# Second layer's heads: value products of 112 columns, taken in turns with the next group's score products

**Trace summary.** The page is one execution under the profiler, slowest core; times in us unless marked ns, Lnnn a source line. Parts: engine busy times, 40 slices in busy tenths (PEclk is TensorE's granted clock), DMA queues, the critical chain, the costliest instruction groups (busy, mean ns, idle before and its releaser), DMA issues.

```text
span 576.9 us, 9772 instructions
## 1 busy us (share of the span) xinstructions
PE 522.3 (91%) x3430; PEld 496.0 (86%) x3430; DVE 379.8 (66%) x934; ACT 255.8 (44%) x531; POOL 226.3 (39%) x186
## 2 busy tenths in 40 slices
PE   5799887979999999999999699899688789999996
PEld 5799776979999999999999599587566778999995
DVE  1666758746656666666663866989866566466765
ACT  0347561335445544554551246764640255243432
POOL 1403102746556765776567014674632000031300
PEclk9999969989999999999999899978787599799999
DMA  8740001855567756765662440000202000000001
GB/s 348 267 191 1 2 0 32 319 167 183 176 202 240 276 197 207 254 260 190 216 212 70 123 151 1 1 2 0 77 1 75 1 0 2 2 0 1 2 0 62
DMA packets 22634, 65.03 MB, mean 113 GB/s; under 512 B 6432, under 2 KB 15008, under 8 KB 19776
## 3 DMA queue, kind: packets, MB, share of 16 engines
q1 hardware_dynamic: 20192, 59.55, 29.4%
q0 software_dynamic: 2400, 4.93, 2.5%
HBM read 55.50 MB, written 8.97 MB: 112 GB/s over the span
## 4 chain that ended last, share of the span: by engine, by line
PE 65%; DVE 8%; ACT 4%; issue 2%; DMA 1%; POOL 1%; SPq 0%; DVEq 0%
PE bank L662 21%; PE bank L682 11%; PE bank L445 10%; PE bank L1071 4%; PE bank L1086 4%; PE bank L1101 4%; PE bank L462 3%; PE bank L469 2%; PE bank L1126 2%; PE bank L698 1%; ACT XB L1348 1%; PE bank L910 1%; DVE H L1867 1%; DVE Y L1583 1%; POOL marked_rows L1467 1%
## 5 line engine op out<-in xcount | busy, mean ns | idle before, releaser
L725 POOL TENSOR_TENSOR w0l<-stage,w0h 128x768 fp32r<-128x768 f32 x34 | 62.5, 1837 | 81.9 <-ACT w0h L709 69.6
L682 PE MATMUL bank<-w0d,a0h 128*128 128x192 f32 x492 | 84.5, 330 | 1.3 <-DVE a0h L764 1.3
L682 PEld LDWEIGHTS bank<-w0d,a0h 128*128 128x128 f32 x492 | 80.8, 192 | 1.6 <-DVE a0h L764 1.6
L757 DVE TENSOR_SCALAR a0t<-bank 128x256 f32<-128x256 f32 (+1 forms) x114 | 50.7, 445 | 40.9 <-PE bank L662 40.6
L736 ACT ACTIVATE bank<-bank 128x256 f32<-128x256 f32 x96 | 35.3, 368 | 85.3 <-PE bank L662 81.3
L662 PE MATMUL bank<-XWh,w0h 128*128 128x256 f32 x192 | 56.5, 294 | 0.0
L662 PE MATMUL bank<-XWh,w0t 128*128 128x256 f32 x192 | 54.4, 284 | 0.0
L662 PE MATMUL bank<-XWh,w0l 128*128 128x256 f32 x192 | 53.9, 281 | 0.0
L662 PE MATMUL bank<-XWl,w0h 128*128 128x256 f32 x192 | 53.9, 281 | 0.0
L662 PE MATMUL bank<-XWl,w0t 128*128 128x256 f32 x192 | 53.9, 281 | 0.0
L445 PE MATMUL bank<-X,w1h 128*128 128x384 f32 x144 | 49.6, 344 | 1.9 <-DVE a1hf L600 1.9
(11 more groups left out here) (256 smaller groups left out, 1297.8 us busy)
## 6 DMA issues: line engine op xcount, KB each, us to landing
stage<-moe0w SPq DMA_DIRECT2D x18, 1536.0 KB, 7.1
w0d<-moe0d SPq DMA_DIRECT2D x18, 576.0 KB, 3.9
stage<-moe1w SPq DMA_DIRECT2D x4, 1056.0 KB, 5.1
marked_rows<-zero SPq DMA_DIRECT2D x4, 772.0 KB, 12.7
patch<-patches SPq DMA_DIRECT2D x4, 768.0 KB, 7.8
XR<-marked_rows SPq DMA_DIRECT2D x16, 192.0 KB, 3.6
G<-slots_out SPq DMA_DIRECT2D x6, 288.0 KB, 4.7
XR<-marked_rows SPq DMA_DIRECT2D x16, 65.0 KB, 3.8
```

Of the source, the lines that this page charges most:

```text
L682: last = nc.tensor.matmul(dst, A0["h"][qpar][:, fc, t * P:(t + 1) * P], W0[par]["down"][:, fc, :], start=(fc == these[0]), stop=(fc == the ...
L725: ins = engine.tensor_tensor(W0[par]["l"][:, mat, :], src, W0[par]["h"][:, mat, :].bitcast(F32), ALU.subtract)
L757: nc.vector.tensor_scalar(A0["t"][fc % 2][:, 0:width], bank[2 + fc % 2][:, 0:width], LIMIT, -LIMIT, ALU.min, ALU.max).then_inc(S0["clip_re ...
```

**Starting point.**

- time, median of 3 runs: 580.51 us (579.1 to 580.84)
- profiled execution: time 578.74 us, span 576.9 us
- TensorE matmul busy: 522.3 us, 91% of the span
- VectorE busy: 379.8 us, 66%
- mean granted TensorE clock: 0.938 of full speed
- value products (L1101), 11 groups: 29.7 us busy, mean 274 ns a record
- score products (L1086), 11 groups: 37.5 us busy

**Computes.**

```python
kv = jnp.einsum('blhd,blhe->blhde', k, v)
F_t = jnp.cumsum(exp_s[..., None] * kv, axis=1)
G_t = jnp.cumsum(s_i[..., None] * kv, axis=1)
H_t = jnp.cumsum(kv, axis=1)
...
M = alpha[..., None] * F_t + beta[..., None] * G_t + gamma[..., None] * H_t
out = jnp.einsum('blhd,blhde->blhe', q, M)
mu = jnp.mean(out, axis=-1, keepdims=True)
var = jnp.mean(jnp.square(out - mu), axis=-1, keepdims=True)
out = (out - mu) / jnp.sqrt(var + 1e-05)
return out.reshape(B, L, D) @ Wo.T
```

**Patch.** The twelve value products of a group are split into four quarters of three, and each quarter is issued behind one of the four score products of the next group. Each value product has 112 columns in place of 48: its own 48 and those that follow in the same buffer, as far as the buffer goes. The extra columns land where the next head's product writes afterwards, or behind the sixth head in columns of the bank that nobody reads. The output products of later groups are issued behind the four pairs. The last group's value products have no score products beside them.

```diff
--- before.py
+++ after.py
@@ -99,6 +99,7 @@
 CHAIN_IN = ((7,), (), (8,), (9,), (10, 11), (12,), (13,), (14,))
 SCORES = ((0, 0, 4, 3, 0), (0, 4, 6, 4, 0), (1, 0, 2, 4, 2), (1, 2, 6, 5, 0))
 CHAIN_BANK = [(6, 7)[i % 2] if i < CHAIN_AT[-1] else (1, 7)[i % 2] for i in range(len(CHAIN))]
+VCOLS = 112
 BATCH_OF = [b for b, (g0, g1) in enumerate(BATCHES) for _ in range(g0, g1)]
 
 
@@ -1078,29 +1079,35 @@
                     chain(link)
                     link += 1
 
-            def head_A(g):
-                pe.wait_ge(l1_Tc, (HH + 1) * (g + 1))
-                for half, c0, c1, b, at in SCORES:
-                    if g and at == 0:
-                        pe.wait_ge(l1_Am, 3 * (g - 1) + b - 2)
-                    last = nc.tensor.matmul(bank[b][0:GW, at * GW:(at + c1 - c0) * GW], kT1[g % 2][:, half, :],
-                                            qT1[g % 2][:, half, c0:c1, :].rearrange("p c q -> p (c q)"),
-                                            start=True, stop=True)
-                    if (at + c1 - c0) == 4:
-                        last.then_inc(l1_A, 1)
-
-            def head_O(g):
-                pe.wait_ge(l1_vw, g // 2 + 1)
-                if g:
-                    pe.wait_ge(l1_ow, 2 * g)
-                else:
-                    pe.wait_ge(l1_read, CHAIN_AT[-1])
-                for h in range(HEADS):
+            def head_scores(g, piece):
+
+                half, c0, c1, b, at = SCORES[piece]
+                if piece == 0:
+                    pe.wait_ge(l1_Tc, (HH + 1) * (g + 1))
+                if g and at == 0:
+                    pe.wait_ge(l1_Am, 3 * (g - 1) + b - 2)
+                last = nc.tensor.matmul(bank[b][0:GW, at * GW:(at + c1 - c0) * GW], kT1[g % 2][:, half, :],
+                                        qT1[g % 2][:, half, c0:c1, :].rearrange("p c q -> p (c q)"),
+                                        start=True, stop=True)
+                if (at + c1 - c0) == 4:
+                    last.then_inc(l1_A, 1)
+
+            def head_values(g, quarter):
+
+                if quarter == 0:
+                    pe.wait_ge(l1_vw, g // 2 + 1)
+                    if g:
+                        pe.wait_ge(l1_ow, 2 * g)
+                    else:
+                        pe.wait_ge(l1_read, CHAIN_AT[-1])
+                for h in range(3 * quarter, 3 * quarter + 3):
                     if h % 4 == 0:
                         pe.wait_ge(l1_Am, 3 * g + h // 4 + 1)
+                    at = (g % 2 * HEADS + h) * 3 * HD
+                    n = min(VCOLS, 2 * HEADS * 3 * HD - at)
                     last = nc.tensor.matmul(
-                        bank[(2, 6)[h // HH]][0:GW, h % HH * 3 * HD:(h % HH + 1) * 3 * HD], AT[g % 2][:, h, :],
-                        VW[g // 2 % 2][:, g % 2, h, :, :].rearrange("p i d -> p (i d)"), start=True, stop=True)
+                        bank[(2, 6)[h // HH]][0:GW, h % HH * 3 * HD:h % HH * 3 * HD + n], AT[g % 2][:, h, :],
+                        VW[g // 2 % 2][:].rearrange("p g h i d -> p (g h i d)")[:, at:at + n], start=True, stop=True)
                     if h % HH == HH - 1:
                         last.then_inc(l1_O, 1)
 
@@ -1134,16 +1141,16 @@
                     head_T(g + 1)
                 for i in outs[0:1]:
                     head_out(i)
-                head_A(g)
-                for i in outs[1:2]:
-                    head_out(i)
-                if g:
-                    head_O(g - 1)
-                for i in outs[2:3]:
+                for piece in range(4):
+                    head_scores(g, piece)
+                    if g:
+                        head_values(g - 1, piece)
+                for i in outs[1:3]:
                     head_out(i)
                 for i in CHAIN_IN[g] if g < len(CHAIN_IN) else ():
                     chain(i)
-            head_O(GROUPS - 1)
+            for quarter in range(4):
+                head_values(GROUPS - 1, quarter)
             transposes(3, 0)
             head_out(7)
             pe.wait_ge(l1_Oc, GROUPS)
```

**Predicted.** It took the chain of waits on which TensorE and VectorE take turns in the second layer's head stage as the bound: 580.5 plus 3.1 for order less 2.3 for clock, 581.3 us, range 576.8 to 585.5.

**Outcome.** The kernel now needs 0.86% more time.

| | kernel before | the change |
|---|---|---|
| median, 10 runs each | 580.67 us | 585.34 us |
| ratio, 95% interval | 1 | 1.0086 (1.0061 to 1.011) |
| span of the profiled execution | 576.9 us | 583.7 us |
| mean granted TensorE clock | 0.938 | 0.938 |
| VectorE's waits for score products, head stage | 8.2 us | 18.6 us |

The account below looks back on a forecast made before the run.

Parts of the forecast that it names:

- 3.1 for the order: Second layer's head stage: score pieces behind the wait, plus 1.4 us, and a later last score bank, 1.7 us.
- 2.3 for the clock: Last group's value products, 4.52 us at the low clock: 2.3 us come back if wider products keep the clock.
- two opposed mechanisms: Second layer's head stage: the new order costs 3.1 us; the clock held by wider products gives back 2.3 us.
- The wider value products cost nothing, because a weight load sets their time: Head stage's value products: 112 columns, about 188 ns, fit under the weight load; zero, within 0.1 us a group.
- The first value quarter waits for VectorE's combination and now holds three score products behind it, plus 1.4 us at the second group: Second group, wait ending at 374.15 us: score pieces of 1.45 us, done before it, now come after; plus 1.4.
- The last score bank comes 1.7 us later, charged once, because elsewhere VectorE is already behind: Head stage: last score bank 1.7 us later, charged once where VectorE waits, as at 413.33 us, and goes on to combine.
- Wider products hold the clock, 2.3 us back: After 392 us, clock 0.55 despite busy TensorE: wider products may hold it; last group's value products regain 2.3 us.
- Two slow stints that were put down to real idle time: Head stage: clock dips that follow real idle were forecast to stay, with no gain counted.
- The strongest way to a faster kernel: two more slow stints fall from 3.7 to 2.2 us and the order costs nothing, 576 us: Full clock through most of the head stage speeds two score stints on the chain: 576 us; faster by over 0.3%: 0.34.

**Why the prediction missed by 4 us.**

The prediction was 581.3 us (580.5 plus 3.1 for the order less 2.3 for the clock), with a range of 576.8 to 585.5, and 585.34 were measured, just inside it. Its direction, slightly slower, and its two opposed mechanisms were right. The sizes of both terms were not, and by luck their errors partly hid each other.

The main cause of the slower kernel is the alternation: on TensorE, a quarter of one group's value products (which VectorE combines) stands behind each of the next group's four score products (which VectorE masks). It delays the score products that VectorE waits for, and with 112 columns in both kernels of one session it cost 10.6 us (585.62 against 574.97 us). The wider products alone made the kernel faster, 574.97 and 575.31 us in two sessions against 580.67 us in the first session's runs of the kernel before. The change adds the two. Of the kernels, the one before varied most: beside its runs of two later sessions the full change stood at ratios of 0.9984 (0.9956 to 1.0012) and 1.001 (0.995 to 1.007), so the loss of 0.9% is that of the first session.

- *The wider value products cost nothing, because a weight load sets their time.* Right: at the full clock a group of twelve takes 2.26 to 2.32 us with 112 columns and 2.23 with 48, at most 0.09 us more. At the score products' rate (2.18 us for 1296 columns) the added columns would take 1.3 us, an estimate. The Trainium skill, "TensorE: Matmul & The Clock Gate", Back-to-back issue gap, says that the spacing of load and product pairs is set by both operations together; the trace agrees in so far as the columns alone do not set it.
- *The first value quarter waits for VectorE's combination and now holds three score products behind it, plus 1.4 us at the second group.* Right in kind. TensorE stood for 1.87 us there, and from the end of the first group's value products to the end of the second's it took 8.6 us, against 6.6 with the wider products in the old order: plus 2.0, part of it because the clock fell after the wait (the third quarter took 1.12 us, against 0.58 at the full clock).
- *The last score bank comes 1.7 us later, charged once, because elsewhere VectorE is already behind.* This step failed. VectorE was waiting, and not behind, in more places than one: already in the kernel before it waited for score products 12 times, 8.2 us in all, and for the last score bank in four groups and not in one. With the full change it waited for that bank in eight of eleven groups, and for scores 18.6 us in all, against 4.0 with the wider products in the old order. It takes its work in order, so the norms or key factors, the combination, the output additions and TensorE's next quarters all moved with the third mask. The stage's lag behind the wider products in the old order grew mainly at four of eleven groups, by 2.0, 3.4, 1.4 and 4.2 us (ends of the second, sixth, eighth and tenth group's value products), not at one or two. Putting VectorE's combination ahead of its third mask, with TensorE's order unchanged, took VectorE's waits for scores from 16.2 to 8.3 us and gave back 4.8 us by the medians (580.76 against 585.54). Its runs, 577.52 to 584.94 us, overlap those of the full change, 580.24 to 587.61, so the size is uncertain, and the same order of VectorE was not run without the alternation. TensorE's holds ahead of value products fell with it from 5.1 to 1.0 us, so they belong to this part of the cost. The remaining 5.8 us, by the difference of 10.6 and 4.8, was not isolated and its cause stays open. Value products and scores inside the low-clock stretches are a likely part of it, argued from the trace only.
- *Wider products hold the clock, 2.3 us back.* The mechanism was right, and the term was mis-sized. The last group's value products, which the 2.3 us stood for, fell from 4.52 to 2.52 us. In the old order the width alone took 5.4 to 5.7 us off the first session's 580.67, and the low clock after 392 us and in the last group's value products went away as forecast. Two slow stints that were put down to real idle time went too: the score products at 378.9 us (3.85 us before, 2.35 at 378.1 with the width alone) and at 436.5 (4.04 before, 2.34 at 435.1). In the alternated order the width is worth far more: with 48 columns that kernel took 608.67 us, 23 us above the full change of another session, with the granted clock at 0.50 through the whole stage.
- The sum was plus 3.1 less 2.3. The runs give about plus 10.6 less 5.7, that is plus 4.9, beside the 4.7 measured. That the two agree shows little: 4.9 is the full change of one session (585.62) less the kernel before of another (580.67), and the width alone drops out of it. The kernel before varied by up to 9 us between sessions, and beside its own sessions' runs the width alone stood at 0.9773 and 0.9891, so the 5.7 us are less certain than the order's 10.6.
- *The strongest way to a faster kernel: two more slow stints fall from 3.7 to 2.2 us and the order costs nothing, 576 us.* By its own terms that is 580.5 less 2.3 less 3.0, or 575.2 us. The width alone, which has no cost of the order, took 574.97 and 575.31 us; the full change paid for the order.

The output products' new place, on which the prediction was silent, is not what costs. A kernel with the wider products, the outputs in their new place and only the last score product behind a quarter of the value products took 576.86 us (575.29 to 579.25), beside 575.31 (571.84 to 576.6) of the wider products alone in that session. With the new place alone, at 48 columns and in the old order, one profiled execution had a head stage of 82.8 us, against 85.6 before; its times were too scattered to tell.

**What to carry to other kernels.**

Where a narrow product is bound by its weight load, widening it into columns that are overwritten later costs next to nothing and can hold TensorE's clock; try it alone, before reordering around it. Interleaving two producers on one engine delays the last output of the one that used to go first: ask which engine consumes it in order, what that engine holds back behind it, and count over all groups where it already waits, before charging the delay once. Test the parts of such a change apart, since here one was worth minus 1% and the other plus 2%.

**What the runs showed of the hardware that was not expected.**

- TensorE, busy without a gap by the profile's count, stayed at the lower clock. With 48-column value products taken in turns with score products it was busy for 24.00 of 24 us and then 30.00 of 30, at a granted clock of 0.51 and 0.50; the same order with 112 columns had 1.00 from 390 to 394 us, and 0.86 over the stage from 360 to 457 us.
- The same narrow products in groups of twelve behind whole groups of scores had 0.83 over 360 to 450 us, in the kernel before: the same products in two orders, at two clocks.
- The clock's falls can move from run to run. The full change ran its tenth group's scores and value products at the lower clock in one profiled execution (the first of these scores 1.65 us at 444.2 us) and at the full clock in another (0.89 us at 440.2 us).
